# Routing products and a second expert weight copy on GpSimd, and expert sums held for the query casts

## The diff under test

Three products of each expert choice with the places, and the two products that make the dense gates, are taken from VectorE to GpSimd, with semaphores between them and VectorE's sums; their places in the order move forward, and the first sequence's gates are turned at the end of sequence 0 instead of the start of sequence 1. One search for the top experts and one query cast also stand a little earlier. Of the four weight tiles of a group GpSimd copies two instead of one. In `combine` the sums wait on `q_ready`, until the queries of the last pair of the sequence have been doubled (for the early sequences, of a pair during sequence 2).

```diff
+BY_DVE_TILES = 2
-        GATES_AT = {(0, 1): 0, **{(hp, 7): hp for hp in range(1, 7)}, (7, 1): 7}
+        FIRST_GATES_AT = (7, 1)
+        GATES_AT = {**{(hp, 7): hp for hp in range(1, 7)}, (7, 1): 7}
+        SUMMED_AT = ((3, 6), (4, 4), (4, 6))
...
 (GpSimd, ahead of the scatter)
+            pool.wait_ge(ranks_read, 2)
+            pool.wait_ge(q_ready, cnt(2 * (3 + 2)))
+            for k in range(TOP):
+                pool.wait_ge(places_summed, k)
+                g.tensor_tensor(work, is_choice[k], place, ALU.mult).then_inc(places_picked, 1)
+            pool.wait_ge(gates_summed, 1)
+            g.tensor_tensor(logits, logits, chosen, ALU.mult).then_inc(gates_kept, 1)
+            pool.wait_ge(gates_kept, 1)
+            g.tensor_tensor(logits, logits, small["rden"][:, :].unsqueeze(2).broadcast_to([P, NT, E]), ALU.mult).then_inc(dense_ready, 1)
             pool.wait_ge(routed, 1)
...
 (GpSimd, expert stage)
                 pool.wait_ge(ye_projected, cnt(n - W_RING + 1))
-                e = pool.value_load(expert_of[0:1, n * GROUP + GROUP - 1:(n + 1) * GROUP], min_val=0, max_val=E - 1)
-                g.tensor_copy(we[:, n % W_RING, GROUP - 1, :], experts[:, bass.ds(e, 1), :].rearrange("p a w -> p (a w)")).then_inc(last_we_ready, 1)
+                for t in range(BY_DVE_TILES, GROUP):
+                    e = pool.value_load(expert_of[0:1, n * GROUP + t:n * GROUP + t + 1], min_val=0, max_val=E - 1)
+                    last = g.tensor_copy(we[:, n % W_RING, t, :], experts[:, bass.ds(e, 1), :].rearrange("p a w -> p (a w)"))
+                last.then_inc(last_we_ready, 1)
...
 (GpSimd, combine)
                 pool.wait_ge(o_ready, cnt(i))
+                pool.wait_ge(q_ready, cnt(6 * i + 2 * (HP * EARLY + 3)) if early else cnt(2 * HP * i + 2 * HP))
                 g.tensor_tensor(rest[:, :, :], xr[:, :, :], xin[:, :, :], ALU.add).then_inc(rest_added, 1)
...
 (VectorE, route)
-            def pick_places(k):
-                settle(w.tensor_tensor(work, is_choice[k], place, ALU.mult))
             def sum_places(k):
-                settle(w.tensor_reduce(slot_f[:, :, k], work, AX, ALU.add))
+                dve.wait_ge(places_picked, k + 1)
+                w.tensor_reduce(slot_f[:, :, k], work, AX, ALU.add).then_inc(places_summed, 1)
...
-                if (hp, k) in ((0, 6), (1, 4)):
+                if (hp, k) in ((0, 3), (1, 4)):
                     find_top(B - TOP_LATE + hp)
...
-                if hp in (3, 4, 5) and k == 4:
-                    pick_places(hp - 3)
-                if hp in (3, 4, 5) and k == 6:
-                    sum_places(hp - 3)
-                if (hp, k) == (6, 0):
+                if (hp, k) in SUMMED_AT:
+                    sum_places(SUMMED_AT.index((hp, k)))
+                if (hp, k) == (3, 4):
+                    sum_exps()
+                if (hp, k) == (6, 2):
                     map_tiles()
-                if (hp, k) == (6, 4):
-                    sum_exps()
-                if (hp, k) == (6, 6):
-                    keep_chosen()
...
-                if (hp, k) == (7, 4):
-                    divide_gates()
...
-                    if begins and m in (4, 7):
-                        double_queries(1, 1, m // 7)
+                    if begins and m in (4, 6):
+                        double_queries(1, 1, m // 6)
...
 (VectorE, copy_weights: numbers and copies of BY_DVE_TILES tiles instead of GROUP - 1)
```

More of the change, by code:

```diff
@@ L205, in attention_moe @@
         choice_made, choice_summed = sem("choice_made"), sem("choice_summed")
+        places_picked, places_summed, gates_summed, gates_kept = map(sem, ("places_picked", "places_summed", "gates_summed", "gates_kept"))
         dense_ready, gates_turned, gates_copied, gates_stored = sem("dense_ready"), sem("gates_turned"), sem("gates_copied"), [sem(f"gates_stored{c}") for c in range(2)]
@@ L242, in attention_moe @@
         TOKENS_AT = 6 * PAIR + 4
-        GATES_AT = {(0, 1): 0, **{(hp, 7): hp for hp in range(1, 7)}, (7, 1): 7}
-        assert sorted(GATES_AT.values()) == list(range(B))
+        FIRST_GATES_AT = (7, 1)
+        GATES_AT = {**{(hp, 7): hp for hp in range(1, 7)}, (7, 1): 7}
+        assert sorted(GATES_AT.values()) == list(range(1, B))
+        SUMMED_AT = ((3, 6), (4, 4), (4, 6))
         END = B * HP - 1
@@ L610, in find_top @@
                                 expert_id[:, :].unsqueeze(1).unsqueeze(1).broadcast_to([P, QT, TOP, E]), ALU.is_equal).then_inc(choice_made, 1)
-            def pick_places(k):
-                settle(w.tensor_tensor(work, is_choice[k], place, ALU.mult))
             def sum_places(k):
-                settle(w.tensor_reduce(slot_f[:, :, k], work, AX, ALU.add))
+                dve.wait_ge(places_picked, k + 1)
+                w.tensor_reduce(slot_f[:, :, k], work, AX, ALU.add).then_inc(places_summed, 1)
                 if k == TOP - 1:
+                    dve.wait_ge(places_summed, TOP)
                     w.tensor_copy(slot_of[:, :, :], slot_f[:, :, :]).then_inc(routed, 1)
@@ L637, in sum_exps @@
                 settle(w.reciprocal(f["rden"][:, :], f["denom"][:, :]))
[L638 to L644, removed]
+                w.tensor_tensor(gate_of[:, :, :], gate_of[:, :, :], f["rden"][:, :].unsqueeze(2).broadcast_to([P, NT, TOP]), ALU.mult).then_inc(gates_summed, 1)
             def route(hp, k):
-                if (hp, k) in ((0, 6), (1, 4)):
+                if (hp, k) in ((0, 3), (1, 4)):
                     find_top(B - TOP_LATE + hp)
@@ L732, in copy_weights @@
                 dve.wait_ge(ye_projected, cnt(g - W_RING + 1))
-                _, numbers = nc.values_load_multi_w_load_instructions(expert_of[0:1, g * GROUP:(g + 1) * GROUP - 1], engines=[mybir.EngineType.DVE], min_val=0, max_val=E - 1)
+                _, numbers = nc.values_load_multi_w_load_instructions(expert_of[0:1, g * GROUP:g * GROUP + BY_DVE_TILES], engines=[mybir.EngineType.DVE], min_val=0, max_val=E - 1)
                 for t, e in enumerate(numbers):
@@ L917, in attend @@
                         a_.activation(gate_of[:, :, :], gate_of[:, :, :], ACT.Exp).then_inc(exp_done, 1)
+                    if begins and divmod(m - 1, PAIR) == FIRST_GATES_AT:
+                        copy_gates(0)
                     if early and not first and divmod(m - 1, PAIR) in GATES_AT:
@@ L1213, in turn_gates @@
                 else:
-                    pe.wait_ge(v_ready, cnt(V_COUNT * i + (V_BEFORE if c == 0 else V_COUNT)))
+                    pe.wait_ge(v_ready, cnt(V_COUNT * i + V_COUNT))
                     pe.wait_ge(k_ready, cnt(2 * (p + 1)))
@@ L1279, in attend @@
                             pe.wait_ge(map_ready, 1)
+                        if begins and hp == 7:
+                            pe.wait_ge(gates_copied, 1)
                         if early and not first:
-                            pe.wait_ge(gates_copied, sum(at < (hp, k) for at in GATES_AT))
+                            pe.wait_ge(gates_copied, 1 + sum(at < (hp, k) for at in GATES_AT))
                         project_keys(p + 1, (hp + 1) % HP)
@@ L1292, in attend @@
                         turn_map(p)
+                    if begins and (hp, k) == FIRST_GATES_AT:
+                        pe.wait_ge(map_ready, 1)
+                        turn_gates(i, 0, p, k)
                     if early and not first and (hp, k) in GATES_AT:
```

## The program it belongs to

```python
xn = layernorm(x)                                   # x: 8 x 512 x 128
q, k, v = xn @ Wq, xn @ Wk, xn @ Wv                 # 16 heads of 64
probs = softmax(q @ k.T / 8 + position_bias)        # 512 x 512 per head
attention = (probs @ v) @ Wo
aff = softmax(xn @ Wr + br)                         # 31 experts
vals, idx = top_k(aff, 3)                           # 3 experts per token
routed = sum over the 3: vals * (gelu(xn @ We1[e] + Be1[e]) @ We2[e] + Be2[e])
shared = gelu(xn @ ws1 + bs1) @ ws2 + bs2
out = x + attention + shared + routed + xn
```

## The kernel as it stood

| | us |
|---|---|
| time, median of 3 runs | 1138.38 (1135.88 to 1140.77) |
| time of the profiled execution | 1137.31 |
| its span | 1135.6 |
| TensorE busy | 1096.4 (97%) |
| VectorE busy | 866.5 (76%) |
| ScalarE busy | 873.3 (77%) |
| GpSimd busy | 312.1 (27%) |
| TensorE's wait for the gates of the first sequence (L1175) | 1.0 |
| GpSimd copy of a weight tile (L439), 32 of them | 0.406 each |
| VectorE copies of weight tiles (L735), 96 of them | 22.6 in all |
| GpSimd product of 128 x 1536 (L463) | 2.77 |
| GpSimd sum of 128 x 512 (L468) | 1.32 |

### One profiled run, no edit

How to read it: one execution, slowest core, us unless ns; L and a number is a source line. 1 busy time by engine, 2 the same in 40 slices (tenths; PEclk the granted TensorE clock), 3 DMA queues, 4 the chain that set the end, 5 groups by cost and what they waited for, 6 DMA issues and landing times.

```text
span 1135.6 us, 22605 instructions
## 1 busy us (share of the span) xinstructions
PE 1096.4 (97%) x7029; PEld 790.1 (70%) x7029; DVE 866.5 (76%) x2705; ACT 873.3 (77%) x2024; POOL 312.1 (27%) x354
## 2 busy tenths in 40 slices
PE   6989999999899999999999999999999999999998
PEld 3666666777689967666677767776777776677765
DVE  6798887777645588877877787777777777778774
ACT  4776777788756688777888778887888778887885
POOL 4210067775011166770600042002400070002000
PEclk7999999999999999999999999999999999999999
DMA  6790012223257722110200010001100020000000
GB/s 207 242 409 37 1 47 81 71 73 143 84 163 220 201 60 56 50 49 6 68 10 1 1 54 25 1 2 30 48 1 1 21 58 1 1 1 22 1 1 10
DMA packets 67715, 72.71 MB, mean 64 GB/s; under 512 B 6482, under 2 KB 55409, under 8 KB 67473
## 3 DMA queue, kind: packets, MB, share of 16 engines
q1 hardware_dynamic: 38000, 37.68, 10.4%
q0 software_dynamic: 8224, 19.41, 5.7%
q10 hardware_dynamic: 21376, 14.21, 4.0%
HBM read 41.34 MB, written 29.93 MB: 63 GB/s over the span
## 4 chain that ended last, share of the span: by engine, by line
PE 85%; DVE 7%; issue 4%; DMA 2%; ACT 2%; DVEq 0%; ACTq 0%; SPq 0%
PE bank L1165 20%; PE bank L1145 18%; PE bank L1236 9%; PE bank L1235 9%; PE bank L1176 5%; PE bank L1059 4%; PE bank L1061 4%; PE bank L1060 4%; PE bank L1314 3%; PE bank L1152 2%; PE bank L1322 2%; DVE ctxT L533 2%; PE bank L1305 1%; PE bank L1175 1%; DVE arena L689 1%
## 5 line engine op out<-in xcount | busy, mean ns | idle before, releaser
L892 ACT ACTIVATE arena<-arena,zmin 128x512 f32<-128x512 f32 x512 | 371.4, 725 | 134.3 <-DVE zmin L689 129.5
L689 DVE CUSTOM_DVE_ANT_0 arena<-bank,strip 128x512 f32<-128x512 f32 x512 | 351.1, 688 | 114.6 <-issue 104.2
L867 ACT COPY arena<-bank 128x512 f32<-128x512 f32 x512 | 294.3, 576 | 63.9 <-PE bank L1145 60.5
L1145 PEld LDWEIGHTS bank<-mirror,arena 128*128 128x128 f32 x2048 | 241.8, 140 | 112.2 <-issue 34.3
L1145 PE MATMUL bank<-mirror,arena 128*128 128x128 f32 x2048 | 314.5, 276 | 5.2 <-ACT arena L867 5.1
L1165 PE MATMUL bank<-arena 128*64 128x256 f32 x2048 | 249.1, 385 | 1.8 <-DVE arena L556 1.8
L1235 PE MATMUL bank<-keys,q_high 128*128 128x512 f32 x512 | 247.8, 484 | 1.2 <-DVE zmin L689 1.1
L1165 PEld LDWEIGHTS bank<-arena 128*64 128x64 f32 x2048 | 136.0, 136 | 103.8 <-issue 44.8
L1236 PE MATMUL bank<-keys,q_low 128*128 128x512 f32 x512 | 203.0, 396 | 0.0
L461 POOL TENSOR_TENSOR xin_rest<-xr,xin_rest 128x512 f32<-128x512 f32 x8 | 10.3, 1282 | 410.0 <-DVE o L549 410.0
L1235 PEld LDWEIGHTS bank<-keys,q_high 128*128 128x128 f32 x512 | 97.1, 190 | 25.0 <-issue 16.2
(11 more groups left out here) (186 smaller groups left out, 1344.9 us busy)
## 6 DMA issues: line engine op xcount, KB each, us to landing
expert_slots<-picked SPq DMA_DIRECT2D x16, 512.0 KB, 12.7
picked<-expert_slots SPq DMA_DIRECT2D x32, 256.0 KB, 3.2
expert_outputs<-arena ACTq DMA_DIRECT2D x32, 256.0 KB, 3.6
strip<-bias_by_position SPq DMA_DIRECT2D x16, 448.0 KB, 6.0
xr<-normalised POOLq DMA_DIRECT2D x12, 256.0 KB, 3.4
arena<-in_expert_rows_dram ACTq DMA_DIRECT2D x1, 2698.5 KB, 11.2
arena<-_attn_hidden_states_dram SPq DMA_DIRECT2D x8, 256.0 KB, 5.2
normalised<-arena SPq DMA_DIRECT2D x2, 1024.0 KB, 6.7
```

The costliest lines, as they stand in the source:

```text
L689: w.tensor_tensor_reduce(out=probs[:, m % RING, :], in0=score_bank[m % 2][:, :], in1=strip[:, u, (QT - 1 - qt) * P:(QT - 1 - qt) * P + S], ...
L867: a_.copy(pT[:, half % 2, a, :, m % 2 * P:(m % 2 + 1) * P], turn_bank[m % 2][:, :].rearrange("p (k q) -> p k q", k=QT)).then_inc(pT_ready, 1)
L892: a_.activation(tile, tile, ACT.Exp, bias=zmin[:, k:k + 1], scale=-1.0, accum_out=psums[:, parity, qt, a:a + 1]).then_inc(exped, 1)
L1145: last = T.transpose(turn_bank[m % 2][:, kt * P:(kt + 1) * P], probs[:, m % RING, kt * P:(kt + 1) * P], mirror[:, :])
```

## Forecast, written ahead of the run

VectorE was taken to set the expert stage's order, TensorE to be almost always busy elsewhere. Terms 1.5 + 1.5 + 1.0 made 4 us off 1138.4, stated as 1134.2 us; 1129 to 1141 in 8 of 10 cases.

## Timing with the edit

Change in run time: -1.0%.

The changed kernel takes 1126.53 us (median of 4 runs, 1123.58 to 1127.14) beside 1137.13 us for the kernel before (median of 4): ratio 0.9897, 95% interval 0.9866 to 0.9929. It is 10.6 us faster, where about 4 had been forecast.

A forecast was written before the change was run, and what follows sets the result against it.

The forecast's parts named there:

- The hold of the sums: Expert sums on GpSimd, about 8 us per sequence, held until late in a sequence: expected to gain nothing, TensorE being almost always busy.
- The weight copies: Expert stage: with two copies on GpSimd a group falls from 2.36 to 2.25 us or stays; 0 to 3 us, likely 1.5.
- The routing on GpSimd: First sequence: five sheet products of 1.19 us each leave VectorE, 6 us in all; about 1.5 us reaches the end.
- TensorE's wait of 1.0 us for the first sequence's gates: First sequence's gates are stored earlier, so TensorE's wait for them goes: 1.0 us less.
- The case on the other side: Expert stage: GpSimd's register loads, 0.98 us each, run in series; group 2.76 us, 12 us added, 1148 us; slower given 0.12.

## Looking back

### Why the prediction was wrong

The kernel before takes 1137.1 us (1137.5 over 25 later runs) and the changed one 1126.5; 1134.2 had been forecast, with 1129 as the lowest likely time. The direction was right. The main cause of the miss, and half of the gain, is one wait: GpSimd's sums of expert outputs no longer run while VectorE casts queries. With that wait alone added to the kernel before, it took 1132.1 us, 0.9955 of before (0.9941 to 0.9969).

- **The hold of the sums: this step failed.** Holding GpSimd's sums until late in a sequence was put at nothing, because TensorE "is almost always busy there". That holds in the late sequences (99.8 of 100 us between 600 and 700 us). In sequence 2 the trace of before had TensorE busy for 46.4 of 50 us between 450 and 500 us, and four query casts of 1.41, 1.45, 0.65 and 1.40 us where the median is 0.42. A cast that begins while GpSimd runs an elementwise operation ends just after that operation, the score tiles behind it come late, and TensorE waits: pair 6 of its eight pairs of heads took 19.33 us instead of 14.96, and pairs 4 and 5 together 1.1 us more. Aiming the sums at the casts of every sequence made the kernel 30.5 us slower than the changed one, with casts of up to 2.72 us. The Trainium skill, "SBUF — State Buffer", section "Who interferes with whom", says that a copy or cast of VectorE can run in a mode that takes a second pair of SBUF ports, which it shares with GpSimd as an exclusive lock, so that whichever issues second blocks until the first has finished. By that rule, the traces agree: the casts of SBUF to SBUF waited for the rest of the running GpSimd operation (2.71 us for one that began 0.33 us into a product of 2.76), and the shift of a score tile, which reads PSUM, stayed at 0.69 us beside it. That the lock is the mechanism was not tried apart from this; that a running GpSimd operation holds the cast back was.
- **The weight copies: right mechanism, size too small.** Two of a group's four weight tiles, not one, are copied by GpSimd. VectorE was seen to set the order of the expert stage at 2.36 us a group, and to hand it to TensorE at about 2.25, with GpSimd needing 2.1 to 2.4. Measured were 2.22 for the group (2.25 in the mean, where before has 2.39) and 2.06 for GpSimd. The term was put at 1.5 us, 3 at most, because GpSimd's second copy was given up to 0.99 us behind its first; it takes 0.67. The split alone gave 1132.0 us, 0.9948 of before (0.9934 to 0.9963), 5.5 us; in traces with like clocks it is 4.7 to 5.6 us, over the top of the forecast term.
- **The routing on GpSimd: put at 1.5 us, measured none.** With the routing part and the gates alone changed, the kernel took 1137.1 us, 0.9997 of before (0.9976 to 1.0017), where 2.5 us had been forecast for both; stretches of the traces without a fall of the clock give about 1.0. The products did leave VectorE, but GpSimd's last one, 1.86 us, holds up the cast of the slots, which took 1.62 us instead of 0.21, and pair 4 of the first sequence grew by 1.4 us. This is the very collision that the hold removes elsewhere.
- **TensorE's wait of 1.0 us for the first sequence's gates: gone as forecast, but replaced.** At the end of the first sequence TensorE now waits 1.6 us for ScalarE's copy of these gates. The old wait was not a steady one either: it took 0.7 and 0.5 us in two other traces with the old order.
- **The case on the other side**, two register loads in series on GpSimd (2.76 us a group), did not come: GpSimd idles only 0.27 us between its two copies, the second load included.

The forecast by terms (sums, copies, routing, gates) was 0 + 1.5 + 1.5 + 1.0 us; measured in the two traces are 5.5 (sums, 1.2 of it the clock), 4.7 (copies) and 0.0 (routing and gates together, with a fall of the clock in the changed kernel's trace alone). The terms give 1138.4 - 4.0 = 1134.4 us, not the 1134.2 stated; and 1138.4 + 12 is 1150.4, so the 1148 us of the other side holds only with the 2.5 us of routing and gates taken off.

### What to carry to other kernels

When an operation of an engine sometimes takes three times its median, that is a finding: list minimum, median and maximum of each group and look at what ran beside the slow ones, before a change is costed by the median. Where GpSimd runs long elementwise operations, look at which SBUF-to-SBUF copies and casts of VectorE can begin inside them, and place the GpSimd work by the tile, behind the last of them; a wait on a semaphore that exists already can do this. Whether a slow cast costs anything is read from the period of its pair: one of 1.51 us cost nothing, while four within one pair cost 4.4 us without any fall of the clock when the sums were aimed at them. A busy share is to be read in the stretch where the change acts, not in the quiet ones, and two traces are best compared between the same points of the program.

### What the runs showed of the hardware

- Query casts from SBUF to SBUF (64 x 512, 0.42 us) took up to 2.72 us beside elementwise operations of GpSimd, and a cast of 128 x 96 from float to integer 1.61 instead of 0.21; each ended with the GpSimd operation or up to 0.3 us after it. GpSimd itself lost little: three sums took 4.09 us beside the casts and 4.01 apart from them.
- A stall of TensorE of this size can cost more than itself: of equal stalls of 4.4 us, those in which the granted clock fell (0.92 over the pair) cost 5.6.
- On GpSimd a register load and copy behind another copy took 0.67 us from start to start in nearly all of the 32 groups, while the first copy after a release came 0.97 us after it.
